# The sum of the two rope products on VectorE instead of GpSimd, and the queries' rest part ahead of the fourth rope

## What was changed

The sum `turn + swap` of each unit leaves GpSimd and becomes the last instruction of `turn_unit` on VectorE, with the same semaphore behind it. On VectorE `rest_part(2)` changes places with `turn_unit(3)`.

```diff
@@ gpsimd
-            def add_turn(u):
-
-                gp.wait_ge(S("sine_done"), u + 1)
-                gp.tensor_tensor(rotated(u), turn[u % 3][:], swap[u % 3][:], ALU.add).then_inc(S("roped"), 1)
-
@@
             gp.tensor_copy(xql[:], xl[:, :, SHARE - 1::SHARE]).then_inc(S("xq_low"), 1)
-            add_turn(0)
-            add_turn(1)
             low_part(0)
-            add_turn(2)
             gp.wait_ge(S("roped"), QUERIES + 1)
             gp.wait_ge(S("hmask_ld"), 16)
             spread_queries(0)
             low_part(1)
-            add_turn(3)
             low_part(2)
-            add_turn(4)
             spread_queries(1)
             low_part(3)
             low_part(4)
@@ vector
                 ve.tensor_tensor(sw, sw, sine, ALU.mult).then_inc(S("sine_done"), 1)
+                ve.wait_ge(S("sine_done"), u + 1)
+                ve.tensor_tensor(rotated(u), turn[u % 3][:], swap[u % 3][:], ALU.add).then_inc(S("roped"), 1)
@@ vector
             turn_unit(2)
             rest_part(1)
+            rest_part(2)
             turn_unit(3)
-            rest_part(2)
             ve.wait_ge(S("max_cleared"), 2)
             read_max(0)
```

## What the kernel has to compute

```python
x = layernorm(x + attn(x))           # x: (2, 1024, 512), 32 heads of 16
x = layernorm(x + ffn(x))
# in attn:
q, k, v = split(einsum('btc,oc->bto', x, w_attn))
rot = concatenate([-u[..., d2:], u[..., :d2]])   # for u = q and u = k
u = u * cos + rot * sin                          # rope
scores = where(causal, q @ k.T / sqrt(hd), -inf)
y = softmax(scores) @ v + gate * softmax(q @ ak.T / sqrt(C)) @ av
```

## Where the time went without the edit

| | before |
|---|---|
| time, median of 3 | 205.44 us (205.18 to 205.45) |
| profiled execution's own time | 203.13 us |
| its span, slowest core | 201.4 us (cores 199.6 to 201.4) |
| TensorE busy | 181.2 us, 90% |
| VectorE busy | 147.7 us, 73% |
| ScalarE busy | 96.7 us, 48% |
| GpSimd busy | 105.3 us, 52% |
| chain that ended last | TensorE 61%, VectorE 27% |

### One profiled run, no edit

One profiled execution on the slowest core, in us unless ns is written; L12 is line 12 of the kernel. 1 busy time (PEld: TensorE's weight loads), 2 busy tenths in 40 slices (PEclk: granted clock), 3 DMA queues, 4 the chain that ended last, 5 costly groups with the idle time before them and its releaser, 6 DMA issues.

```text
span 201.4 us, 3853 instructions; the slowest of 8 cores (199.6 to 201.4 us)
## 1 busy us (share of the span) xinstructions
PE 181.2 (90%) x1478; PEld 130.8 (65%) x1478; DVE 147.7 (73%) x359; ACT 96.7 (48%) x174; POOL 105.3 (52%) x125
## 2 busy tenths in 40 slices
PE   7899999897699986699999999999998995999960
PEld 7788898675376863387455555556555785888850
DVE  0265699999999688976989899898406259834384
ACT  3478246423606411447575858585898242050200
POOL 8445045379977877403467676837332482164400
PEclk9999999999789999559999999999999998599998
DMA  4999920040449998970029605920571000000011
GB/s 94 308 282 353 271 77 3 0 156 0 158 156 218 241 279 245 241 239 0 3 78 234 215 3 127 228 97 3 150 268 57 2 3 2 0 0 0 3 52 54
DMA packets 11507, 24.68 MB, mean 123 GB/s; under 512 B 2768, under 2 KB 2976, under 8 KB 10400
## 3 DMA queue, kind: packets, MB, share of 16 engines
q1 hardware_dynamic: 11488, 24.43, 42.2%
HBM read 19.97 MB, written 4.46 MB: 121 GB/s over the span
## 4 chain that ended last, share of the span: by engine, by line
PE 61%; DVE 27%; issue 4%; ACT 3%; DMA 3%; SPq 0%; POOL 0%; DVEq 0%
PE ps L278 10%; PE ps L1083 9%; PE ps L280 9%; PE ps L279 9%; PE ps L1133 8%; PE ps L1118 8%; DVE ps L768 4%; DVE swap L711 3%; DMA x_raw<-in_xT 3%; DVE swap L709 3%; DVE wvl L823 2%; DVE swap L716 2%; DVE turn L708 2%; DVE qst L800 2%; DVE mx L770 2%
## 5 line engine op out<-in xcount | busy, mean ns | idle before, releaser
L637 ACT ACTIVATE pt<-ps 128x480 f32<-128x480 f32 (+1 forms) x80 | 43.7, 559 | 23.5 <-PE ps L1118 23.1
L1083 PE MATMUL ps<-khr,qbd 128*128 128x512 f32 (+2 forms) x96 | 35.3, 420 | 5.4 <-DVE mx L768 2.2
L424 POOL TENSOR_SCALAR_AFFINE_SELECT pt<-pt 128x128 f32<-128x128 f32 x64 | 18.0, 308 | 36.3 <-ACT pt L637 36.3
L768 DVE CUSTOM_DVE_ANT_0 ps<-ps,cmask 128x128 f32<-128x128 f32 (+3 forms) x64 | 30.4, 509 | 3.4 <-PE ps L1083 3.0
L1118 PE MATMUL ps<-qst,kst 112*128 112x224 bf16 (+7 forms) x256 | 30.8, 234 | 0.0
L1133 PE MATMUL ps<-pt,vb 128*32 128x32 f32 (+7 forms) x512 | 28.0, 297 | 1.1 <-ACT yts L612 0.6
L770 DVE TENSOR_REDUCE mx<-ps 128x1 f32<-128x512 f32 x32 | 21.8, 687 | 4.9 <-PE ps L1083 4.7
L1083 PEld LDWEIGHTS ps<-khr,qbd 128*128 128x128 f32 x96 | 17.1, 200 | 11.9 <-DVE mx L768 5.6
L1118 PEld LDWEIGHTS ps<-qst,kst 112*128 112x128 bf16 x256 | 15.7, 100 | 11.0 <-ACT pt L637 4.1
L1133 PEld LDWEIGHTS ps<-pt,vb 128*32 128x32 f32 x512 | 10.4, 108 | 13.0 <-issue 8.1
L409 POOL TENSOR_TENSOR turn<-turn,swap 128x1024 f32<-128x1024 f32 x4 | 10.7, 2684 | 10.9 <-DVE swap L711 10.9
(11 more groups left out here) (167 smaller groups left out, 389.4 us busy)
## 6 DMA issues: line engine op xcount, KB each, us to landing
kst<-k_parts_d SPq DMA_DIRECT2D x24, 256.0 KB, 6.1
k_parts_d<-parts SPq DMA_DIRECT2D x4, 768.0 KB, 7.9
x_raw<-in_xT SPq DMA_DIRECT2D x8, 256.0 KB, 7.3
wbl_raw<-in_B_T SPq DMA_DIRECT2D x2, 1024.0 KB, 9.4
qst<-q_parts_d SPq DMA_DIRECT2D x6, 256.0 KB, 5.1
wk_raw<-in_wkT SPq DMA_DIRECT2D x4, 256.0 KB, 6.8
wq_raw<-in_wqT SPq DMA_DIRECT2D x1, 1024.0 KB, 11.2
cs<-in_cs SPq DMA_DIRECT2D x1, 1024.0 KB, 13.0
```

The source lines that it names most:

```text
L424: gp.affine_select(out=blk, in_=blk, compare_op=ALU.is_ge, fill=0.0, base=SHARE - 1, pattern=[[0, HG], [SHARE, QB]], channel_multiplier=-1 ...
L637: act.activation(dst, src, ACT.Exp, scale=float(HD) ** -0.5).then_inc(S("exp_done"), 1)
L768: last = ve.tensor_tensor_reduce(blk, blk, cmask[:, BANK - nk * P:], 1.0, NEG, ALU.add, ALU.max, m[:, 0, qb:qb + 1])
L1083: last = pe.matmul(out[:, col:col + nk * P], qbd[g % QBD_BUFS][:, qb].rearrange("p h q -> p (h q)"), khr[:, a, P * k0:P * (k0 + nk)], star ...
```

## Expected

The prediction took VectorE's chain up to the first reads of the maxima, and TensorE's third maximum, as the bound. It summed 205.4 + 3 (later first read) + about 0.2 (clock) = 208.6 us, range 206.2 to 211.0.

## On the chip

New time over old: 1.0237, so slower.

The kernel after takes 210.0 us against 205.44 us before. The ratio is 1.0237, with a 95% interval of 1.021 to 1.0265: about 4.6 us slower by the medians. Ratios leave out runs in which a die, four of the cores, ran at a lowered clock or which took over 1.5% more than the fastest of their kernel; the six runs with values 3 first (217.6 to 222.6 us) are all of the first kind, so of these only the trace is read, on cores 0 to 3.

A forecast was written before the change was run, and what follows sets the result against it.

The forecast's parts named there:

- The first two sums are nearly paid for by the weight rest: On VectorE, the first two sums' +2.3 us are nearly paid by 2.2 us from a weight rest beside a GpSimd sum.
- VectorE idles about 2 us while ScalarE makes two casts: Ahead of the queries' rest, two casts of 1.05 us each idle VectorE; the fourth rope's shuffle ends near 51, not 45.1.
- Sine and sum follow, and the first read moves from 51.05 to about 54: On VectorE behind the fourth rope's shuffle, sine and sum put the first read of the maxima 3 us later.
- The fifth rope's sum is repaid: On VectorE, the fifth rope's own sum, 1.15 us, is about repaid by sums GpSimd no longer runs beside it.
- The order costs more: On VectorE, the queries' rest waits for ScalarE casts; first two maxima move from 47.01 to about 51, first read 3 us later.
- What counts is when TensorE gets its third maximum: TensorE's third maximum, at 51.97 us before the change, is what counts; behind it TensorE is nearly gapless to 72 us.
- The clock costs a little more behind the pause, and later gaps give a little back: TensorE's longer pause costs it a little granted clock, later gaps give a little back; about 0.2 us in the sum.
- The strongest way to the other side: Vanished GpSimd sums relieve VectorE, idle time is filled, maxima come 1.5 us earlier: 204.0 us; chance of faster 0.10.

The follow-up runs named there:

- values 3 first: The kernel after the change, with values 3 ahead of the first two maxima on TensorE; time not measured, its runs of 217.6 to 222.6 us being at a lowered clock.
- high part first on ScalarE: The kernel after the change, with the queries' high part ahead of the middle part of unit 1 on ScalarE; ratio 1.0109 (1.0036 to 1.0182).

## Afterwards

### Why the prediction was right, and where its terms were off

The main cause: in this stretch VectorE's own chain of work sets the time, and the change lengthened it by 5.3 us up to its first read of the maxima. It came there 32.66 us after the first rope's start instead of 27.40, on every core, and TensorE's first scores came 4.4 us later. Of the 5.3 us, 2.06 are idle time behind two ScalarE casts and 1.6 the stretch of the fourth rope's sum beside GpSimd's second spread of the queries (an elementwise copy of the queries times a head mask). Taking both away, by one exchange on ScalarE and one wait on GpSimd, with the sums and the new order kept, brought the first read back to 29.8 us, the first scores to 58.2 (before: 56.7), and the time to 1.0003 of before (0.995 to 1.0056). Taken away alone, the idle time gave back 1.3 us at the first read, since other work then met GpSimd, and the stretch 1.6. The 2.4 us that are left at the first read are the price of the sums less what VectorE's other work got back.

The account of that stretch, by steps from one start to the next (core 5 before, core 7 after). These rows add up to +5.29 us, and the steps that are not listed to -0.02:

| step | before | after | difference |
|---|---|---|---|
| first two ropes, with their sums after | 7.31 | 9.82 | +2.51 |
| values' weight rest | 4.63 | 2.41 | -2.22 |
| third rope's sine product, with its sum after | 1.76 | 3.02 | +1.26 |
| rest of unit 1, with the idle time after | 1.13 | 3.28 | +2.15 |
| queries' rest | 3.09 | 2.78 | -0.31 |
| fourth rope's sine product | 2.83 | 2.01 | -0.82 |
| fourth rope's sum | - | 2.72 | +2.72 |

Point by point:

- The first two sums are nearly paid for by the weight rest: right, +2.51 against -2.22 us. The one weight rest of four that had taken 2.90 us beside a GpSimd sum now takes its 0.68.
- On VectorE, the queries' rest stands ahead of the fourth rope, so that VectorE idles about 2 us while ScalarE makes two casts, and the fourth rope's shuffle ends near 51 us: right. The idle time was 2.06 us, the shuffle ended at 51.35, and the first two maxima started at 51.50.
- "Sine and sum follow, and the first read moves from 51.05 to about 54": this is the term that missed. It had taken both as undisturbed, 2.4 us. They took 4.7: the sine product 1.98 us, beside GpSimd's low part of the queries up to 52.28, and the sum 2.80, and the read came at 56.12. With the fourth and fifth sums out of GpSimd's order, its second spread of the queries moved up from about 59 to 52.24 us, into the fourth sum. With that spread alone held back the sum took 1.22 us, the first scores came 1.6 us earlier, and the ratio was 1.0056 instead of 1.0237. The forecast read was 2.1 us too early by this term, and the forecast time, 208.6 us against 210.0, was low.
- The fifth rope's sum is repaid: right. From the first read to the adapter keys' spread VectorE took 8.97 us before and 8.72 after.
- "The order costs more" than the sums: missed as an attribution. The order alone gave 1.0075 and the sums alone 1.0037 (0.9989 to 1.0085); together they gave 1.0237, about twice the two added. Each half alone earns back its price on VectorE: without the new order the queries' rest fell from 3.17 to 1.22 us, and without the sums on VectorE the idle time of 3.37 us let GpSimd finish first, and the sine product fell from 2.90 to 1.23. With both, GpSimd's remaining work falls on the queries' rest (2.86 us) and on the sum (2.80). So the total came near its forecast in part by luck: the same reasoning gave 208.8 us for the order alone, and 206.4 to 206.9 were measured.
- "What counts is when TensorE gets its third maximum", and with it the first maxima and TensorE's pause as part of the path: not so. In the kernel with the new order alone the pause was 5.0 us and the third maximum came 3.3 to 4.5 us later than before, yet the first scores came only 0.7 to 1.4 us later. With the second spread held back, the pause stayed 5.9 us and the third maximum came anywhere from 32.8 to 34.2 us after the first rope's start, by the core, and the first scores at 59.5 us on all eight. With a block of the values moved into the pause, the wait ahead of the first maxima fell from 5.9 to 1.85 us, and the third maximum stayed at 33.6 us and the first scores at 61.1 to 61.9. What the first scores follow is VectorE's later product that spreads the adapter keys: they come 19.7 us behind it on most cores of each of the five kernels with the sums on VectorE. No run moved that product alone, so this rests on the agreement of the five.
- The clock costs a little more behind the pause, and later gaps give a little back: the fall is shown, its price is not split off. After the change the granted clock was 0.50 to 0.65 in 51 to 56 us on every core; before it was 1.00 on six of eight. Up to the first scores the slower stretch is mostly covered by VectorE, since the first scores follow it.
- The strongest way to the other side, that vanished GpSimd sums relieve VectorE: the mechanism is real, and big (2.22 us in the weight rest; 1.95 in the queries' rest with the sums alone), but it pays at best for the sums themselves.

The stretched products have one pattern. Each ends 1.1 us behind the end of the GpSimd instruction that was running, which is nearly its own undisturbed step of 1.14 us: before, the fourth sine product began at 45.13 us and ended at 48.03, beside a GpSimd spread that ended at 46.95; after, the sum that began at 53.40 ended at 56.2, beside a spread that ended at 55.12. The cosine products, which read one of their inputs from PSUM, took 1.21 to 1.23 us each time. The Trainium skill, page "SBUF — State Buffer", section "Who interferes with whom", says that a VectorE instruction with two SBUF inputs contends with a GpSimd instruction that reads SBUF, and that the ports which the two engines share are an exclusive lock. The traces here agree: the queries' sum of 1.22 us and the fourth rope's of 2.80 us have the same shape, and holding back that one GpSimd instruction made the second 1.22 us again.

What stays open lies behind the first scores. With the second spread held back the scores moved by 1.6 us and the ratio by 0.0181, which is 3.7 us. A part of this is the clock of the slowest core: it was 0.934 or 0.935 in all three runs behind the 1.0237, and in seven of ten with the spread held back. Among runs with 0.933 to 0.935 the times stay closer to the scores:

| | first scores | times at 0.933 to 0.935 |
|---|---|---|
| after | 61.1 to 61.4 | 209.8 to 210.1 us |
| high part first on ScalarE | 59.8 to 60.1 | 207.9, 208.0 us |
| second spread held back | 59.5 | 207.5 to 208.6 us |
| both of these | 58.2 to 58.4 | 206.6 to 206.8 us |
| new order, sums on GpSimd | 57.4 to 58.0 | 206.4 to 206.9 us |

The last row shows that the scores do not set all of it. The kernel before had 0.941 or 0.942 in its slowest core in the 26 runs of 204.2 to 205.8 us beside the experiments and has no row here. What decides the clock that the slowest core is granted, no run here was made to tell.

### What to carry to other kernels

When work moves off an engine, look at what that engine does next: its later instructions move up, and where both engines read two SBUF operands, a meeting cost VectorE here the whole rest of GpSimd's instruction. Price two halves of a change together, not one by one: here each half alone cost little (0.4% and 0.75%), because each used slack that the other half takes away, and the two together cost 4.6 us. And an engine that has slack can be made to wait until a critical instruction of the other is done: one added wait on GpSimd brought the first scores back by 1.6 of 4.4 us, and the ratio from 1.0237 to 1.0056.

### What the runs showed of the hardware

The cores of one execution were granted different clocks for the same program, for 15 us at a time. The example shows what this does to the slowest core. Busy time by stretch in the kernel after (stretch, length, then busy us and instructions of TensorE, weight load, VectorE, ScalarE, GpSimd, then the granted clock, DMA share and GB/s), first core 0:

```profile
86.00:91.00 5.00, 3.22 (x21) 2.08 (x20) 4.80 (x18) 2.36 (x5) 0.85 (x3) 0.82 0.95 238
91.00:96.00 5.00, 4.94 (x47) 4.11 (x45) 4.40 (x10) 4.14 (x9) 0.83 (x3) 1.00 0.28 99
96.00:101.00 5.00, 5.00 (x53) 2.57 (x53) 4.94 (x17) 3.34 (x7) 3.26 (x6) 1.00 0.01 3
```

and core 3 of the same execution:

```profile
86.00:91.00 5.00, 3.22 (x16) 2.03 (x15) 4.79 (x18) 1.92 (x4) 1.08 (x3) 0.50 0.97 243
91.00:96.00 5.00, 5.00 (x24) 4.48 (x23) 2.48 (x6) 2.15 (x5) 0.00 (x0) 0.50 0.26 97
96.00:101.00 5.00, 5.00 (x30) 3.94 (x28) 2.27 (x4) 2.69 (x6) 1.08 (x4) 0.50 0.00 0
```

Their first scores started 0.2 us apart (84.17 and 84.39 us), and the spans ended at 202.8 and 207.9 us: 4.9 us more between the two cores behind the first scores. Core 3 stood at 0.50, the lower of TensorE's two levels, through all of 86 to 101 us, and from 106 us on both cores had 1.00 until TensorE was done. Up to the first scores they had run alike: counted from the first rope's start, the first maxima came at 28.0 us and the first scores at 61.1 us on both. Since the slowest core is the metric, the times repeated less well than the stages: 1.6 us at the first scores showed as 3.7 us in the ratio when the spread was held back, and the exchange on ScalarE on top of it, 1.3 us at the scores, as 1.1. The start of a stage, counted from a common event on each core, was the steadier measure: each kernel's first reads agreed within 0.06 us over all cores, and the ten times with the spread held back lie 3.7 us apart.
